# Moving x and the result one 128-partition tile at a time in a two-layer convolution kernel

### What is the reference?

```python
def _L0_conv_ref(x, conv_w, conv_b, h0):
    y = conv_general_dilated(x, conv_w, ...3x3, padding 1...) + conv_b
    y = y.reshape(B, T, 3 * HID, HT, WD)                 # B=4, T=64, HID=64
    f_gate, i_gate, h_tilde = jnp.split(y, 3, axis=2)
    ...
    # a gated recurrence over the T steps, written in logarithms
    return out.reshape(B * T, HID, HT, WD)

def _L1_conv_ref(x):                                      # masked batch norm
    m = x.sum(axis=1) != 0
    ...                                                   # sums over all 256 images
    inv = 1.0 / jnp.sqrt(var + EPS)
    ...

x = x + _L0_conv_ref(_gn(x), conv_w, conv_b, h0)          # _gn: group norm, 32 groups
x = x + _L1_conv_ref(_gn(x))
return x
```

### What was edited?

X is loaded one tile (two images, 128 partitions) at a time where it was loaded one half of the partitions (two images, both tiles) at a time, and the result is stored the same way; each store waits for its own tile. The number of transfers and the bytes of each stay the same. Which sequence lies in which half of tile 1 is swapped, so `XA` and the initial state are loaded to match; `XA` still comes in two 64-partition transfers. `sequences_of` takes the place of `images_of`.

```diff
     x_v = x.rearrange("(b t) c h w -> b t c (h w)", b=SEQS)
-    out_v = out.rearrange("(b t) c h w -> b t c (h w)", b=SEQS)
+    x_q = x.rearrange("(k e t) c h w -> t k e c (h w)", k=TILES, e=2)
+    out_q = out.rearrange("(k e t) c h w -> t k e c (h w)", k=TILES, e=2)
...
-        def images_of(v, g, half):
-
-
-            v = v[0::3] if half == 0 else v[1:3]
+        def sequences_of(v, g, k):
+
             if g.i is None:
-                return v[:, g.plus].rearrange("k c p -> c k p")
-            return v[:, bass.ds(g.value(1), 1)].rearrange("k a c p -> (a c) k p")
+                return v[g.plus, k]
+            return v[bass.ds(g.value(1), 1), k].rearrange("a e c p -> (a e) c p")
...
                 slot = TILES * x_slot(g)
+                for k in range(TILES):
+                    sp.dma_start(X[:, slot + k, :], sequences_of(x_q, g, k)).then_inc(loaded[g.slot(XRING)], 16)
                 for half in range(2):
-                    sp.dma_start(X[rows_of(half), slot:slot + TILES, :], images_of(x_v, g, half))\
-                        .then_inc(loaded[g.slot(XRING)], 16)
-                for half in range(2):
-                    sp.dma_start(XA[rows_of(half), g.slot(2), :], step_of(x_v[2 + half], g))\
+                    sp.dma_start(XA[rows_of(half), g.slot(2), :], step_of(x_v[3 - half], g))\
                         .then_inc(loaded[g.slot(XRING)], 16)
...
-                half, k = ((0, 0), (1, 0), (1, 1), (0, 1))[seq]
+                half, k = ((0, 0), (1, 0), (0, 1), (1, 1))[seq]
...
             def put(p):
-                sp.wait_ge(s["out0_ready"], p + 1)
-                sp.wait_ge(s["out1_ready"], p + 1)
-                for image in range(2):
-                    sp.dma_start(images_of(out_v, At(None, group_at(p)), image),
-                                 x1_flat(p)[rows_of(image)].rearrange("c (k x) -> c k x", k=TILES))\
-                        .then_inc(out_stored[p % KEPT], 16)
+                for k in range(TILES):
+                    sp.wait_ge(s[f"out{k}_ready"], p + 1)
+                    sp.dma_start(out_q[group_at(p), k], x1_tile(p, k)).then_inc(out_stored[p % KEPT], 16)
```

### What does the profiler show before the change?

The page is one execution under the profiler, slowest core; times in us unless marked ns, Lnnn a source line. Parts: engine busy times, 40 slices in busy tenths (PEclk is TensorE's granted clock), DMA queues, the critical chain, the costliest instruction groups (busy, mean ns, idle before and its releaser), DMA issues.

```text
span 1869.4 us, 65782 instructions
## 1 busy us (share of the span) xinstructions
PE 1675.2 (90%) x28465; PEld 858.3 (46%) x28465; DVE 1635.1 (87%) x2763; ACT 1202.0 (64%) x1221; POOL 815.4 (44%) x533
## 2 busy tenths in 40 slices
PE   5999999999999999999999999999999995666430
PEld 3655555555555555555555555565555552000000
DVE  5799999999999999999999999999999988999660
ACT  4566666666666666666666666666666654999760
POOL 4555555555555555555555555555454552000000
PEclk9999999999999999999999999999999997555555
DMA  8355555554545444444545555455433306999999
GB/s 177 93 138 137 138 137 137 130 130 120 137 136 137 133 130 133 132 129 132 137 137 137 137 137 137 137 133 130 106 88 83 88 18 224 345 423 424 423 420 384
DMA packets 99863, 317.25 MB, mean 170 GB/s; under 512 B 11105, under 2 KB 44769, under 8 KB 86305
## 3 DMA queue, kind: packets, MB, share of 16 engines
q1 hardware_dynamic: 99616, 313.41, 55.7%
HBM read 191.20 MB, written 122.16 MB: 168 GB/s over the span
## 4 chain that ended last, share of the span: by engine, by line
PE 82%; DMA 10%; ACT 3%; DVE 2%; issue 1%; SPq 0%; ACTq 0%; DVEq 0%
PE conv L497 78%; PE sums L509 3%; DMA out_dram<-X 2%; DMA out_dram<-XN 1%; DMA out_dram<-XA 1%; DMA out_dram<-MB 1%; DMA out_dram<-H 1%; DMA H<-x_dram 1%; DMA X<-x_dram 1%; DMA XN<-x_dram 1%; ACT F L695 1%; ACT S L695 1%; ACT X L703 1%; DMA XA<-in_x 0%; DMA mask_dram<-MK 0%
## 5 line engine op out<-in xcount | busy, mean ns | idle before, releaser
L497 PE MATMUL conv<-XH,wst 64*64 64x496 f16 (+3 forms) x18432 | 1037.0, 373 | 2.5 <-DVE wst L963 2.5
L497 PEld LDWEIGHTS conv<-XH,wst 64*64 64x64 f16 x18432 | 552.2, 107 | 464.7 <-issue 53.9
L735 POOL TENSOR_TENSOR X<-X,H 128x1024 f32<-128x1024 f32 x127 | 357.7, 2816 | 655.0 <-DVE H L885 655.0
L497 PE MATMUL conv<-XL,wst 64*64 64x496 f16 (+3 forms) x9216 | 536.2, 372 | 0.4 <-issue 0.4
L497 PEld LDWEIGHTS conv<-XL,wst 64*64 64x64 f16 x9216 | 278.8, 107 | 213.1 <-issue 3.9
L627 ACT ACTIVATE S<-conv,both 128x1024 f32<-128x1024 f32 x127 | 153.0, 1204 | 291.3 <-PE conv L497 290.5
L610 ACT ACTIVATE F<-conv,both 128x1024 f32<-128x1024 f32 x128 | 154.3, 1205 | 262.4 <-PE conv L497 262.4
L906 DVE SCALAR_TENSOR_TENSOR Y<-MB,Y 128x1024 f32<-128x1024 f16 x126 | 281.1, 2267 | 1.5 <-DMA MB<-mask_dram 1.5
L726 POOL TENSOR_TENSOR XL<-XN,XH 128x1024 f16<-128x1024 f32 x128 | 270.9, 2140 | 6.9 <-ACT XH L602 6.9
L575 PE MATMUL conv<-MA,wst 32*128 32x512 f16 x256 | 131.1, 616 | 100.7 <-ACT F L695 48.2
L880 DVE TENSOR_TENSOR Tc<-Tc,S 128x1024 f32<-128x1024 f32 x127 | 155.6, 1225 | 56.3 <-ACT Tc L628 55.9
(11 more groups left out here) (146 smaller groups left out, 1239.3 us busy)
## 6 DMA issues: line engine op xcount, KB each, us to landing
X<-in_x SPq DMA_DIRECT2D x128, 512.0 KB, 6.4
x_dram<-X SPq DMA_DIRECT2D x52, 1024.0 KB, 5.9
out_dram<-X SPq DMA_DIRECT2D x72, 512.0 KB, 15.8
XA<-in_x SPq DMA_DIRECT2D x128, 256.0 KB, 7.4
MB<-mask_dram SPq DMA_DIRECT2D x126, 256.0 KB, 4.1
X<-x_dram SPq DMA_DIRECT2D x24, 1024.0 KB, 17.3
Y<-x_dram SPq DMA_DIRECT2D x6, 1024.0 KB, 17.3
out_dram<-Y SPq DMA_DIRECT2D x12, 512.0 KB, 15.8
```

What stands on the lines that cost most here:

```text
L497: last = mm(to, wst[rows_of(from_half), TAPS * wpart + tap, outs], source, start=(n == 0), stop=(n == len(PASSES) - 1))
L735: nc.gpsimd.tensor_tensor(at, at, pixels(H, h), ALU.add).then_inc(s["x1_ready"], 1)
```

### What were the times without the change?

| | before |
|---|---|
| time, median of 3 (lowest, highest) | 1871.22 us (1871.03, 1874.05) |
| profiled execution | 1871.17 us, span 1869.4 us |
| TensorE busy | 1675.2 us, 90% |
| VectorE busy | 1635.1 us, 87% |
| ScalarE busy | 1202.0 us, 64% |
| DMA traffic | 317.25 MB, mean 170 GB/s |
| DMA engines' busy share, by 40ths of the span | 0.4 to 0.5 in most of the loop, 0.9 or more in the final pass |
| chain that ended last | PE 82%, DMA 10%, ACT 3%, DVE 2% |

### What did the forecast say?

Bounds: the first load of x at the start, TensorE in the loop, DMA at the final pass's end. 1871.2 - 2.3 (start) - 4.5 (ramp) - 1 (end) = 1863.4 us, between 1857.5 and 1868.5.

### What happened to the run time?

Slower: a run takes 100.4% more time than it did.

| | before | changed |
|---|---|---|
| time, median of 4 | 1871.12 us (1870.74 to 1874.05) | 3751.28 us (3750.51 to 3752.08) |
| ratio to before, 95% interval | | 2.0042 [2.0014, 2.0069] |
| span of the profiled execution | 1869.4 us | 3750.0 us |
| first store of the result issued | 1591.56 us | 2366.93 us |
| from there to the end | 277.8 us | 1383.1 us |

The kernel takes twice as long, where 1863.4 us was predicted. Both passes lost: the first 775.4 us, the final one 1105.2 us, together the 1880.6 us between the two spans.

The account below looks back on a forecast made before the run.

Parts of the forecast that it names:

- The step that failed: Transfers of X and the result: bytes and transfer counts stay, but they now cover 128 partitions; 64 alone move at half rate.
- The slower rival: Full-width 4 KB stores run at 405 instead of 423 GB/s, costing 11 us: about 1874 us; chance of slower 0.05.
- In the loop TensorE sets the pace: Loop: TensorE is the limit and the 16 DMA engines are about half busy, so cheaper transfers of x bring nothing.
- In the final pass DMA sets the end: Final pass: DMA engines full at 423 GB/s for 204 us, then draining 40 us of queued stores at 415 GB/s.
- The rate of full-width transfers: Start: a 64-partition transfer alone moves at about half rate, so full-width X takes about 2.5 us instead of 4.8.
- Two halves in flight together move at nearly the full rate: Transfers generally: two 64-partition halves in flight together reach nearly full rate, one running alone about half.
- The gain at the start: Start: X load takes about 2.5 us instead of 4.8, and the 2.3 us saved passes through to the first matmul.
- Ramp and end of the final pass: Final pass: 4.5 us gained in its first 24 us, 1 us at the last store, 2.4 us becoming 1.2.
- the sum of gains: Whole kernel: 2.3 us at the start, 4.5 in the final pass's ramp and 1 at its end, off 1871.2 us.

Follow-up runs that it names:

- the run with adjacent images: The whole change, but each tile holds two images neighbouring in DRAM, so its DRAM side is 128 equal rows: 1861.71 us, before 1872.51 us, ratio 0.9941.

### Why was the prediction wrong?

The main cause of the doubled time is that each changed transfer ran on 2 of the 16 DMA engines, because the view of DRAM that it walks has the two images as its outermost dimension. With stores alone in flight the changed kernel moved 53 GB/s at a busy share of 0.13, with two packets in flight at a time. Two runs and a count pin it down: with the outermost size raised to 4 the kernel's stores alone moved 105 GB/s at 0.26 and the kernel took 2610.33 us; with it raised to 128 the kernel took 1861.71 us against 1872.51 before; and the small packets fell by 14 for each changed transfer with 2 pieces, by 12 with 4, and by none with 128. In these runs width, bytes, rows of 4 KB and number of transfers were the same. The Trainium skill, "DMA: Bandwidth & Descriptors", section "Why a DMA increments its semaphore by 16 and not by 1", has the rule by which 2, 4 and 16 come out, and the traces agree with it.

Point by point:

- *The step that failed:* "the change leaves bytes and transfer counts alone; transfers of X and of the result now cover 128 partitions", and from it that full width means full rate. The diff held the other half of the story: the old view was turned to "c k p", 64 channels first, and the new one leads with "e", which is 2. The prediction never asked how many engines a transfer gets; it was 2 of 16, and full width at 53 GB/s.
- *The slower rival* was looked for in the wrong place: a few per cent off the steady rate (405 in place of 423 GB/s, and 1874 us). The changed stores ran at 53, an eighth. With 128 rows outermost the steady rate was the same 423.
- *"In the loop TensorE sets the pace", so that cheaper transfers of x bring nothing there:* right for cheaper ones; but nothing in it covers dearer ones. Those set the pace themselves as soon as they pass some 12 us, since in most of the loop one load is in flight at a time and 11.7 us of work lie between its landing and the next issue. The load went from about 10 to 25.7 us, the group from 24.0 to 37.4 us, and the first pass lost 775.4 us. With the loads alone changed the kernel took 2661.95 us.
- *"In the final pass DMA sets the end":* right, and that is why the stores cost the most. An estimate: the 67.1 MB of the result at 52.8 GB/s, which the packets of the last stretch add up to, are 1271 us, and an eighth of the 43 MB of fetches on the same two engines another 102 us, 1373 us beside 1383.1 measured. With the stores alone changed the kernel took 2976.64 us.
- *The rate of full-width transfers:* right where 16 engines carry them. In the run with adjacent images X came in at 375 GB/s, against 216 to 218 with only half-width loads in flight, and the first load had landed at 8.65 us in place of 10.58: 1.9 us of the predicted 2.3.
- *Two halves in flight together move at nearly the full rate:* this was assumed for the loads too, against the row that it rests on. In the 6.6 us that moved 218 GB/s loads of both halves were queued, one right behind the other. It holds for the long queue of stores at the end, which moved 415 GB/s. The gain at the start was worked out with the 218 GB/s themselves, so this did it no harm.
- *Ramp and end of the final pass, predicted at 4.5 + 1 us:* in the run with adjacent images the first group's tile 1 was ready at 1587.37 us in place of 1591.48, and from there to the end of the span it took 272.8 us in place of 277.9, 5.1 us less. The first fetch went out at 1597.45 us, 11.2 us after the first store in place of 12.4, though the queue still backed up: issuing a pair of stores took 1.49 us at first and 2.51 us later. In the first 24 us the rate was 342 GB/s in place of 292, which is 1.2 MB or 2.8 us; the prediction had 4.5 us there. How the rest divides between the earlier stores and the end was not separated. The remaining 2.2 us were gained inside the first pass and are not explained; the kernel before itself varies by 4.5 us from run to run.

So the sum of gains, 7.8 us, came out near for a kernel that was not the one measured: 9.2 us lie between the profiled executions of the kernel before and of the one with adjacent images. Part of that is luck, since the ramp gave 2.8 us in place of 4.5 and 2.2 us came from elsewhere. For the kernel that was measured the sum priced the width and overlooked the number of engines.

### What carries over to other kernels?

When a transfer's view changes, write down its outermost size on both sides before its width or its bytes: with 2 there, transfers moved 53 GB/s, with 4 they moved 105, and with 64 or 128 there the traffic reached 423. If DMA looks idle in the page while engines wait for it, divide the rate by the share of the 16 engines that is busy: 53 / (0.13 x 16) = 25.5 GB/s for each busy engine, 105 / (0.26 x 16) = 25.2, and 423 / (1.02 x 16) = 25.9 with all of them. The same rate for a busy engine at a share near 2/16 or 4/16 means few engines, not slow ones. And a transfer that is hidden today has a limit: find what its landing releases and what issues the next one (here load + 11.7 us against 24 us) before calling its speed irrelevant.

### What did the runs show of the hardware?

- *Idle engines don't help a narrow transfer.* Two engines moved 53 GB/s and four 105, about 26.4 GB/s each. From 3400 to 3700 us of the changed kernel stores were waiting in SyncE's queue, which needed 238.63 us to issue 24 of them, and the other engines stood idle.
- *A wide transfer is held up by a narrow one ahead of it.* XA still had all 16 engines, yet in the changed kernel its issue took 8.69 us for two and it landed 16.4 us later, behind X on the two busy engines; with X on 16 engines the same two issues took 1.17 us.
- *Half-width transfers, with a short and a long queue.* At the start, with loads of both halves queued one right behind another, they moved 216 to 218 GB/s at a busy share of 1.04 to 1.05, and a packet of 4 KB took a median of about 320 ns in the kernel before. The stores of the kernel before, also both halves in turn, moved 296 GB/s between 4 and 8 us after the first of them was issued, with full engines, and 415 GB/s for 40 us at the end, while SyncE worked through the last 32 of them; there a packet took 159 ns. Full width moved 420 GB/s at the end.

```profile
1596.00:1600.00 4.00, 2.83 (x6) 0.25 (x4) 4.00 (x5) 4.00 (x5) 0.00 (x0) 0.50 1.01 296
```

So stores in halves can come near the full rate. The rows suggest that the longer queue does it; no run tested that, nor whether loads would gain by it too. The Trainium skill, "SBUF — State Buffer", section "Door 1: The DMA port swizzle", gives about 218 GB/s as what transfers on 64 partitions approach, and the trace agrees for the loads. The Trainium skill, "SBUF — State Buffer", section "Can I just issue two DMAs to hit both halves?", says that two such transfers at a time measured only 6% over one. The loads at the start are in line with that; the long queue of stores is not, with 415 beside 218 GB/s, and there the measurement decides.
